# A layer-norm's variances and the V product moved to other slots, a 32-row mask and split FFN input products

### What is the reference?

```python
def attn_layer(x, Wqkv, qs, ksc, Wo):
    q, k, v = split(x @ Wqkv, 3)                 # 16 heads x 64
    q, k = l2norm(q) * qs, l2norm(k) * ksc
    q = q * cos * scale + rotate_half(q) * sin * scale
    k = k * cos / scale + rotate_half(k) * sin / scale
    # windows of 32 queries, 64 keys: the window before and its own
    mask = (it < jb) | (it > jb + 32) | (jb == -1)
    sim = where(mask, -max, einsum('bhwie,bhwje->bhwij', bq, bk2) * 8.0)
    out = einsum('bhwij,bhwje->bhwie', softmax(sim), bv2)
    return out @ Wo

def ffn_layer(x, g, bln, W1, b1, W2, b2):
    mu, var = x.mean(-1), ((x - mu) ** 2).mean(-1)
    xn = (x - mu) / sqrt(var + 1e-05) * g + bln
    a, gate = split(xn @ W1 + b1, 2)             # 341 + 341
    return a * gelu(gate) @ W2 + b2

for i in range(6):
    x = attn_layer(shift_tokens(x), ...) + x
    x = ffn_layer(shift_tokens(x), ...) + x
```

### What does the change do?

- V of tile s is computed in slot s instead of s+1. Vw gets two buffers, and its windows are fetched when the scores of the same tile are done, not of the next; the staging tile Vs and the rotated tile rotA go from two buffers to one.
- The norm's variances are taken at the end of the slot that centres, with centring right behind the scores and epsilon at the end of VectorE's slot.
- The mask, added by two matmuls of a 128 x 128 identity, is added by eight of 32 x 32.
- The FFN's input products go from one float32 matmul each to three of high and low parts; ScalarE and GpSimd make the parts of weights and activations.
- GpSimd subtracts a weight in two halves, and its norm refinement stands last in its slot instead of ahead of those subtractions; weight loads and conversions move by a slot or two.
- At the start, the all-ones matrix is a column made on the chip, the block mask has a DMA of its own, and one temporary of the first attention lies in Vw's second buffer.

```diff
-        rotA = sb("rotA", [P, 2, 2, 2 * HALF])
+        rotA = sb("rotA", [P, 2, 2 * HALF])
...
-        Vs = sb("Vs", [P, 2, INNER])
-        Vw = sb("Vw", [P, NW, HALF])
+        Vs = sb("Vs", [P, INNER])
+        Vw = sb("Vw", [P, 2, NW, HALF])
...
-        xn = sb("xn", [P, CH])
+        xnh = sb("xnh", [P, CH], F32R)
+        xnl = sb("xnl", [P, CH], F32R)
...
                 sp.wait_ge(v_evac, g + 1)
-                if g:
-                    sp.wait_ge(av_done, g)
+                if g >= 2:
+                    sp.wait_ge(av_done, g - 1)
                 else:
                     sp.wait_ge(l4_out, 3 * CHUNKS)
-                sp.dma_start(v_keep[(t + 1) * P:(t + 2) * P], Vs[:, g % 2]).then_inc(v_kept, 16)
+                sp.dma_start(v_keep[(t + 1) * P:(t + 2) * P], Vs[:]).then_inc(v_kept, 16)
                 sp.wait_ge(v_kept, 16 * (g + 2))
-                sp.wait_ge(s_done, min(g + 2, NT))
+                sp.wait_ge(s_done, g + 1)
                 for r in range(2):
                     rows = bass.AP(v_keep.tensor, ((t + 1) * P - WIN) * INNER + r * HALF,
                                    [[INNER, 2 * WIN], [WIN * INNER, NW], [1, HALF]])
-                    sp.dma_start(Vw[64 * r:64 * r + 64], rows).then_inc(placed, 16)
+                    sp.dma_start(Vw[64 * r:64 * r + 64, g % 2], rows).then_inc(placed[g % 2], 16)
...
-                if more and t == 6:
-                    sp.wait_ge(wlo_done, 3 * l + 4)
+                if more and t == 5:
+                    sp.wait_ge(wlo_done, 6 * l + 8)
                     qk_weights(l + 1, 1)
-                if more and t == 10:
-                    sp.wait_ge(wlo_done, 3 * l + 5)
+                if more and t == 9:
+                    sp.wait_ge(wlo_done, 6 * l + 10)
                     v_weights(l + 1)
...
-                if l and t == 5:
+                if l and t == 6:
                     sp.wait_ge(a_done, NB * CHUNKS * l)
                     sp.wait_ge(hm_done, NB * CHUNKS * l)
                     ffn_in_weights(l)
-                if l and t == 6:
+                if l and t == 7:
                     sp.wait_ge(f_done, CHUNKS * l)
                     sp.wait_ge(xout_done, CHUNKS * l)
                     ffn_out_weights(l)
...
-            def weights_low(l, i):
+            def weights_low(l, i, h):
 
                 pool.wait_ge(whi_done, 3 * l + i + 1)
                 w = wqk[:, l % 2, i] if i < 2 else wv[:, l % 2]
-                gp.tensor_tensor(w[:, 1, :], raw(l, i), w[:, 0, :].bitcast(F32), ALU.subtract).then_inc(wlo_done, 1)
+                at = slice(h * HALF, h * HALF + HALF)
+                gp.tensor_tensor(w[:, 1, at], raw(l, i)[:, at], w[:, 0, at].bitcast(F32), ALU.subtract).then_inc(wlo_done, 1)
...
+            def ffn_weights_low(l):
+                pool.wait_ge(w1hi_done, l + 1)
+                gp.tensor_tensor(w1l[:], w1[:], w1h[:].bitcast(F32), ALU.subtract).then_inc(w1lo_done, 1)
+
+            def xn_low(c):
+                pool.wait_ge(aff_done, c + 1)
+                gp.tensor_tensor(xnl[:], ln_sqr[:], xnh[:].bitcast(F32), ALU.subtract).then_inc(xnl_done, 1)
...
                     scale(s, 1)
+                if s + 1 < NT:
+                    add(s + 1, 0)
+                if k == 0 and 0 <= c - 2 < NC:
+                    xn_low(c - 2)
+                if 0 < l < DEPTH and u == 8:
+                    ffn_weights_low(l)
                 if k == 1 and c + 1 < NC:
                     x_low(c + 1)
-                if s + 1 < NT:
-                    add(s + 1, 0)
-                    newton_step(s + 1)
-                l, u = s // TILES, s % TILES
-                if l + 1 < DEPTH and u in (7, 11, 15):
-                    weights_low(l + 1, u // 4 - 1)
+                if l + 1 < DEPTH and 4 <= u < 14 and u % 4 < 2:
+                    weights_low(l + 1, u // 4 - 1, u % 4)
                 if s >= TILES - 5 and (s - (TILES - 5)) % TILES < TPB and (s - (TILES - 5)) // TILES + 1 < DEPTH:
                     table((s - (TILES - 5)) // TILES + 1, (s - (TILES - 5)) % TILES)
+                if s + 1 < NT:
+                    newton_step(s + 1)
...
-                if g >= 2:
-                    act.wait_ge(v_kept, 16 * g)
-                ac.activation(Vs[:, g % 2], ps[:, 4:6, :].rearrange("p a n -> p (a n)"), ACT.Copy).then_inc(v_evac, 1)
+                if g:
+                    act.wait_ge(v_kept, 16 * (g + 1))
+                ac.activation(Vs[:], ps[:, 4:6, :].rearrange("p a n -> p (a n)"), ACT.Copy).then_inc(v_evac, 1)
...
-                    act.wait_ge(var_done, c)
+                    act.wait_ge(xnl_done, c)
                 ac.activation(ln_sqr[:], ps[:, 7, :], ACT.Square).then_inc(lsq_done, 1)
 
+            def ffn_weights_high(l):
+                act.wait_ge(s_win, 64 * (l + 1))
+                ac.activation(w1h[:], w1[:], ACT.Copy).then_inc(w1hi_done, 1)
+
             def affine(c):
-                if c % CHUNKS == 0:
-                    act.wait_ge(s_win, 64 * (c // CHUNKS + 1))
                 act.wait_ge(lnm_done, c + 1)
-                ac.activation(xn[:], xn[:], ACT.Identity, bias=lnb[:], scale=lng[:]).then_inc(aff_done, 1)
+                ac.activation(xnh[:], ln_sqr[:], ACT.Identity, bias=lnb[:], scale=lng[:])
+                ac.activation(ln_sqr[:], ln_sqr[:], ACT.Identity, bias=lnb[:], scale=lng[:]).then_inc(aff_done, 1)
...
-                if 0 <= s - 1 < NT:
-                    evac_v(s - 1)
+                if s < NT:
+                    evac_v(s)
                 if s < NT:
                     inverse_guess(s)
                 if 0 <= s - 3 < NT:
                     evac_o(s - 3)
                 if k == 1 and c + 1 < NC:
                     x_high(c + 1)
-                if 0 <= s - 2 < NT:
-                    evac_p(s - 2)
                 if k == 0 and late:
                     centred_copy(c - 2)
                     centred_square(c - 2)
+                if 0 <= s - 2 < NT:
+                    evac_p(s - 2)
                 if 0 <= s - 1 < NT:
                     exp_bank(s - 1)
                 l, u = s // TILES, s % TILES
-                if l + 1 < DEPTH and u in (6, 10, 14):
-                    weights_high(l + 1, (u - 6) // 4)
+                if 0 < l < DEPTH and u == 8:
+                    ffn_weights_high(l)
+                if l + 1 < DEPTH and u in (4, 8, 12):
+                    weights_high(l + 1, u // 4 - 1)
...
             def products(g, h):
                 dve.wait_ge(sq_done[h], g + 1)
-                if g >= 2:
-                    dve.wait_ge(t_done[h], g - 1)
                 if g:
+                    dve.wait_ge(t_done[h], g)
                     dve.wait_ge(add_done[h], g)
                 t, j = g % TILES, g % TPB
                 if h == 0 and t < TPB:
                     dve.wait_ge(tab_done, TPB * (g // TILES) + j + 1)
                 tab = rot_tab[:, j]
                 qk = ps[:, 0:2, :].rearrange("p a (h d) -> p a h d", d=HD)
-                ve.tensor_tensor(rotA[:, g % 2, h, :].rearrange("p (a h d) -> p a h d", a=2, d=HD), qk,
+                ve.tensor_tensor(rotA[:, h, :].rearrange("p (a h d) -> p a h d", a=2, d=HD), qk,
...
-                ve.tensor_tensor(xn[:], ps[:, 7, :], ln_xc[:], ALU.mult).then_inc(lnm_done, 1)
+                ve.tensor_tensor(ln_sqr[:], ps[:, 7, :], ln_xc[:], ALU.mult).then_inc(lnm_done, 1)
...
-                if k == 1 and late:
-                    ln_eps(c - 2)
...
+                if k == 0 and late:
+                    ln_eps(c - 2)
...
-                for e in range(2):
-
-                    mm(ps[:, 2 + e, :], ident_b[:], mask[:, 0 if first else 1, :].unsqueeze(1).broadcast_to([P, PAIRS, 2 * WIN]),
-                       stop=False, skip_group_check=True)
+                for w in range(NW):
+                    for e in range(2):
+                        r = WIN * ((w + e) % NW)
+                        mm(ps[WIN * w:WIN * w + WIN, 2 + e, :], ident_b[r:r + WIN, r:r + WIN],
+                           mask[r:r + WIN, 0 if first and w == 0 else 1, :].unsqueeze(1).broadcast_to([WIN, PAIRS, 2 * WIN]),
+                           stop=False, skip_group_check=True)
...
             def v(g):
                 l, c = g // TILES, g // TPC
                 if g % TILES == 0:
-                    pe.wait_ge(wlo_done, 3 * l + 3)
-                pe.wait_ge(t_evac[1], g + 1)
+                    pe.wait_ge(wlo_done, 6 * l + 6)
+                if g:
+                    pe.wait_ge(t_evac[1], g)
                 for h in range(2):
                     ins = split_mm(ps[:, 4 + h, :], x_hl[:, c % 2], (g % TPC) * P, wv[:, l % 2], h * HALF)
                 ins.then_inc(v_done, 1)
 
             def prob_transposes(g):
-                pe.wait_ge(v_evac, min(g + 2, NT))
+                pe.wait_ge(v_evac, min(g + 3, NT))
...
-                pe.wait_ge(placed, PLACED * (g + 1))
+                pe.wait_ge(placed[g % 2], PLACED * (g // 2 + 1))
...
+            def ffn_in(m, h):
+
```

(83 more changed lines are left out.)

6 lines of the change are left out of this document (3 added, 3 removed).

### Where does the old version spend its time?

One profiled execution on the slowest core, in us unless ns is written; L12 is line 12 of the kernel. 1 busy time (PEld: TensorE's weight loads), 2 busy tenths in 40 slices (PEclk: granted clock), 3 DMA queues, 4 the chain that ended last, 5 costly groups with the idle time before them and its releaser, 6 DMA issues.

```text
span 1916.4 us, 74333 instructions
## 1 busy us (share of the span) xinstructions
PE 1674.8 (87%) x33124; PEld 1324.2 (69%) x33124; DVE 1325.7 (69%) x1586; ACT 1135.4 (59%) x2212; POOL 1055.6 (55%) x899
## 2 busy tenths in 40 slices
PE   6658889989889999988899989899898888999976
PEld 5346677777677777767677777777677776777753
DVE  3646667767767777767777767777777767777732
ACT  3235566665666665665665665665666655666642
POOL 3245566566566565555665564664665665665510
PEclk8778899999999999999999999999999999999998
DMA  3003444343344343353443443442453433343340
GB/s 109 34 11 77 106 123 109 86 108 90 94 123 105 101 109 96 89 132 85 109 99 87 108 119 89 113 106 79 104 126 94 120 86 91 90 113 94 87 111 22
DMA packets 95438, 183.66 MB, mean 96 GB/s; under 512 B 10024, under 2 KB 29440, under 8 KB 95104
## 3 DMA queue, kind: packets, MB, share of 16 engines
q1 hardware_dynamic: 95120, 178.91, 36.6%
HBM read 126.45 MB, written 52.56 MB: 93 GB/s over the span
## 4 chain that ended last, share of the span: by engine, by line
PE 49%; DMA 15%; issue 12%; ACT 9%; POOL 8%; DVE 6%; SPq 1%; POOLq 0%; DVEq 0%; ACTq 0%
PE ps L818 36%; DMA Vw<-v_keep 13%; PE ps L821 12%; ACT sq L434 3%; DVE rotB L684 2%; POOL rotA L327 2%; POOL rotA L346 2%; DVE nrm L690 2%; ACT prob L461 2%; ACT gl L514 1%; POOL wqk L310 1%; DMA v_keep<-Vs 1%; ACT L509 1%; SPq L235 1%; POOL ln_r L351 1%
## 5 line engine op out<-in xcount | busy, mean ns | idle before, releaser
L327 POOL TENSOR_TENSOR rotA<-rotA,rotB 128x1024 f32<-128x1024 f32 x192 | 455.6, 2373 | 310.6 <-DVE rotB L684 310.5
L818 PE MATMUL ps<-wqk,x_hl 128*128 128x512 f32 x1152 | 358.2, 449 | 18.7 <-DVE rotB L684 16.2
L346 POOL TENSOR_TENSOR rotA<-rotA,rinv 128x1024 f32<-128x1024 f32 x192 | 365.4, 1903 | 9.8
L690 DVE TENSOR_REDUCE nrm<-sq 128x16 f32<-128x1024 f32 x192 | 233.1, 1214 | 164.4 <-ACT sq L434 164.4
L680 DVE TENSOR_TENSOR rotA<-ps,rot_tab 128x1024 f32<-128x1024 f32 x192 | 234.5, 1221 | 124.7 <-ACT sq L434 124.4
L434 ACT ACTIVATE sq<-ps 128x1024 f32<-128x1024 f32 x192 | 196.9, 1026 | 199.7 <-PE ps L818 199.4
L450 ACT ACTIVATE qT<-ps 128x512 f32<-128x512 f32 x192 | 114.7, 598 | 305.2 <-PE ps L821 305.2
L818 PEld LDWEIGHTS ps<-wqk,x_hl 128*128 128x128 f32 x1152 | 222.8, 203 | 96.9 <-issue 40.2
L821 PE MATMUL ps<-mats,rotA 128*128 128x128 f32 x1552 | 226.6, 292 | 31.5 <-ACT kT L451 15.7
L818 PE MATMUL ps<-Vw,PT 64*32 64x64 f32 x12288 | 152.4, 231 | 94.4 <-DMA Vw<-v_keep 47.3
L821 PEld LDWEIGHTS ps<-mats,rotA 128*128 128x128 f32 x1552 | 187.7, 150 | 66.6 <-issue 30.6
(11 more groups left out here) (124 smaller groups left out, 2422.8 us busy)
## 6 DMA issues: line engine op xcount, KB each, us to landing
Vw<-v_keep SPq DMA_DIRECT2D x192, 512.0 KB, 6.7
v_keep<-Vs SPq DMA_DIRECT2D x96, 512.0 KB, 3.2
rot_tab<-in_c_rot SPq DMA_DIRECT2D x48, 128.0 KB, 6.4
w_raw<-in_c_wqk SPq DMA_DIRECT2D x11, 512.0 KB, 7.5
wo<-in_c_wo SPq DMA_DIRECT2D x6, 512.0 KB, 7.2
w_raw<-in_c_wv SPq DMA_DIRECT2D x5, 512.0 KB, 7.2
w<-in_c_w SPq DMA_DIRECT2D x6, 342.0 KB
kT<-in_L_attn_x SPq DMA_DIRECT2D x4, 256.0 KB, 4.3
```

Source lines behind the costliest of these rows:

```text
L327: gp.tensor_tensor(rotA[:, g % 2, h, :], rotA[:, g % 2, h, :], rotB[:, h, :], ALU.add).then_inc(add_done[h], 1)
L346: gp.tensor_tensor(qk, qk, rinv[:, h, :].unsqueeze(2).broadcast_to([P, HEADS, HD]), ALU.mult).then_inc(scaled[h], 1)
L690: ve.tensor_reduce(nrm[:, h, :], sq[:].rearrange("p (a d) -> p a d", d=HD), AX.X, ALU.add).then_inc(nrm_done[h], 1)
L818: return te.matmul(o, lhsT, rhs, start=start, stop=stop, **kw)
```

### What were the times without the change?

| | before |
|---|---|
| median of 3 runs | 1915.12 us (1909.03 to 1919.72) |
| profiled execution | 1918.23 us, span 1916.4 us |
| TensorE matmul busy | 1674.8 us, 87% |
| VectorE busy | 1325.7 us, 69% |
| ScalarE busy | 1135.4 us, 59% |
| GpSimd busy | 1055.6 us, 55% |
| DMA | 183.66 MB, mean 96 GB/s |
| mean granted TensorE clock | 0.95 of full speed |

### What happened to the run time?

Change in run time: -2.8%.

| | before | after |
|---|---|---|
| median of 4 runs | 1917.42 us (1909.03 to 1921.34) | 1864.92 us (1855.06 to 1865.02) |
| span of the profiled execution | 1916.4 us | 1863.2 us |
| TensorE matmul busy | 1674.8 us | 1635.5 us |
| VectorE, ScalarE, GpSimd busy | 1325.7, 1135.4, 1055.6 us | 1332.0, 1156.5, 1105.3 us |
| mean granted TensorE clock | 0.950 | 0.959 |

The ratio is 0.9719 with a 95% interval of 0.9672 to 0.9766: 52.5 us faster, inside the range that was forecast.

A forecast was written before the change was run, and what follows sets the result against it. The prediction took TensorE to bound the layer loop, about 90% busy in most slices. Its terms, -80 - 10 + 6 + 20, made about -64 us: 1851 us, range 1812 to 1900.

The forecast's parts named there:

- the terms for the windows: TensorE's wait for the V windows' DMA: V one slot earlier with a second Vw buffer removes nearly all of 47.3 us.
- GpSimd's order: GpSimd's weight subtractions move from ahead of the next scaling into its idle time: about 10 us gained.
- the wait for the inverse deviations: TensorE's wait behind GpSimd's power: centring, squares and variances in one slot remove 25 of 31.7 us.
- the mask saves 10 us: Eight 32-row mask matmuls overlap, saving perhaps 0.1 us a tile, 10 us in all, or costing as much.
- the FFN products: FFN input products on TensorE: three split matmuls in place of one float matmul cost 6 us more.
- what other waits take back: With TensorE denser, rotary products, evacuations and instruction issue take back some 20 us.
- The rival that it named: V's single staging tile loses 72 us and the mask costs 10 us, ending at 1943 us; slower had chance 0.10.

### Why was the prediction right, and which of its steps were wrong?

**The main cause.** The gain comes from V's move (V of a tile is computed one slot earlier, and its windows have two buffers) and, for a smaller part, from GpSimd's new order (the refinement of the norms behind the weight subtractions, which are made in halves). The kernel with these two, but with the norm, the mask and the FFN products as before, took 1825.06 us, 0.9534 of the kernel before (0.9506 to 0.9561), about 90 us less; the whole change took 0.9719. So these two carry the whole gain and some 35 us more (0.0185 of 1916 us), and the three other parts together cost that. With GpSimd's old order as well, V's move alone took 1867.07 us, 0.9743 (0.9671 to 0.9815); in it the first slot of each layer grew by 20 us in all, since V, now early, waits there for weights that the old order makes late. So V's move is worth 49 us as measured and about 69 us without that loss (an estimate), and the new order about 21 us besides. With V's slot alone put back in the changed kernel, nothing of the gain was left (1918.31 us, 0.9999).

**The forecast time** was 1851 us, the measured 1864.92 us. Sign, size and range held; three of the terms did not. That the time came within 14 us is partly luck, since two misses cancel: the terms for the windows and for GpSimd's order add up to 57 us, and these two parts gave about 90; the terms for norm, mask and FFN products add up to 29 us of gain (25 + 10 - 6), and these three cost 35.

**Right: the windows' wait goes.** 47.3 us of TensorE's waits before, none after. It went in every kernel that had two window buffers. But the second buffer is not enough: with it and V in its old slot, the store of V and the fetch of the windows go out 3 us apart in place of 7 us, and TensorE loses nearly as much again without a named wait (97.7 us of issue against 58.3 us). As a share of the time before, the changed kernel took 1.0201 with slot and buffers both put back, 0.9999 with the slot alone and 0.9719 with neither, so more than half of the step's worth was in the slot, which the prediction took for a mere means to fetch early. (The first of these has waits for weights of its own, which make the buffers' share look larger than it is.)

**Wrong: what removes the wait for the inverse deviations.** The prediction gave 25 us of the 31.7 us to centring, squares and variances in one slot. With the norm put back where it was, this wait was 3.9 us, 2.7 of them at the end of the program where every kernel has them, and the kernel took 1849.2 us, no slower. In the kernel before, the other 29.0 us stood only in slots with s % 16 of 9, 13 and 1, and the power that they wait for is made in the slots 8, 12 and 0, on GpSimd right behind the subtractions of weights that close its slots 7, 11 and 15. GpSimd's timeline there:

```profile
905.96 0.25 POOL L338 TENSOR_TENSOR rinv<-newt,rinv 128x32 f32<-128x32 f32 x1
906.17 2.36 POOL L310 TENSOR_TENSOR wqk<-w_raw,wqk 128x1024 fp32r<-128x1024 f32 x1
908.48 0.73 POOL L316 TENSOR_TENSOR rot_tab<-rot_tab,scales 128x256 f32<-128x256 f32 x1
909.17 1.90 POOL L346 TENSOR_TENSOR rotA<-rotA,rinv 128x1024 f32<-128x1024 f32 x1
...
913.35 1.03 POOL L351 TENSOR_TENSOR ln_r<-ln_ve,minus_half 128x4 f32<-128x4 f32 x1
```

The refined inverse norms are ready at 906.2 us, the scaling starts at 909.2 us because 3.0 us of weight and table work stand between them, and the power (ln_r) comes that much later. With GpSimd's old order on top of V's move, and the norm in its old place, the wait was 24.4 us, 21.6 of them in the slots 9 and 13, and these slots grew by 21 us. The prediction had the move of these subtractions as a step of its own and counted 10 us: it is worth about 21 us, about 30 us if the slots 1 behave like the other two (an estimate: they could not be put back with V early). No run had GpSimd's old order with the norm in its new place, so that the norm's move would have removed the wait by itself is not excluded; with the new order it had nothing left to remove.

**Wrong: the mask saves 10 us.** The step was to add the mask by eight matmuls of 32 rows in place of two full ones. They do overlap as forecast (0.33 us a tile from start to start, 0.52 us before). With the two full matmuls back the kernel took 1839.81 us, 0.9632 against 0.9719, so the small ones cost about 17 us; the intervals (0.9578 to 0.9687 and 0.9672 to 0.9766) overlap slightly. The first twelve slots bear it out, 190 to 192 us in three kernels with the full mask against 203 to 205 us in three with the small one, all with early V. In the slots 12 to 94, 7.8 us of the 15.5 us saved are given back by longer transposes ahead of the mask, and the waits for issue after 300 us are 41.6 us in place of 29.6 us. The Trainium skill, "TensorEngine Tiling (Array Packing)", section "Theoretical Speedup", gives as the theoretical most up to 16 times where both dimensions of the matmuls are small. The trace agrees that they overlap: one behind another, at 0.26 us each (half of the 0.52 us of two full ones, an estimate), eight would take 2.1 us, and they took 0.33 us. Against the two full ones that is 0.19 us less, and the kernel was no faster for it.

**Right within its size: the FFN products.** Three matmuls of high and low parts in place of one float matmul were forecast to cost 6 us; the products take 90.5 us in 83 slots either way, and with the float ones back the kernel took 0.9708 against 0.9719, no difference. The Q and K products win 9 us on TensorE with the split ones (258.0 against 267.2 us), and idle time takes it back: it is 16.4 us more with them.

**Mis-sized: what other waits take back.** 76 us of named waits were removed (47.3 + 29.0), and TensorE's time without matmuls (span less busy) fell by only 14 us, from 241.6 to 227.7 us. The prediction gave back 20 us, it was 62. Most of the excess came with the three parts that cost time: from slot 12 to 94 TensorE was idle for 136.7 us before, 82.8 us with V's move and GpSimd's order alone, and 122.3 us with the whole change. The largest piece stands in slots with s % 4 = 2: these became 0.6 us longer (17.95 against 17.38 us) while the others became 0.6, 1.3 and 1.3 us shorter. There ScalarE has two table loads and three gelus ahead of the evacuations, and TensorE waited 28.4 us for the evacuation of K and 14.8 us for a gelu, where there were 14.4 us for the former and none for the latter. V's move with GpSimd's order, without the three other parts, left 20.3 and none. The wait for the gelu (12 to 15 us) stands in every kernel with split FFN products and in none with float ones, so it comes with the split.

**Missed: the clock.** Close to half of the gain, 25.4 of the 53.7 us in the steady part (slots 12 to 94), is time that was lost to a lower granted clock before and not after (39.1 us before, 13.7 us after; the sum over windows of 5 us of one less the granted clock, times 5 us). The granted clock fell 22 times in this stretch before and 10 times after. Of the 22 falls, 16 came shortly after a halt of TensorE for issue (that is, for nothing that the profile names), 5 after the wait for the inverse deviations and 1 after one for the evacuation of K, each taken as the longest pause shortly before; none came after the wait for the windows. Of TensorE's 20 pauses of 2 us or more, 15 were soon followed by a fall. One such event in the kernel before, TensorE's timeline and then the windows from 952 to 960 us (the third last number is the granted clock):

```profile
951.59 1.19 PE L818 MATMUL ps<-Vw,PT 64*32 64x64 f32 x99 [0.47 <-DVE gl L753]
955.12 0.45 PE L818 MATMUL ps<-Vw,PT 64*32 64x64 f32 x29 [2.34 <-issue]
955.50 1.91 PE L821 MATMUL ps<-mats,rotA 128*128 128x128 f32 x8
957.07 2.53 PE L818 MATMUL ps<-wqk,x_hl 128*128 128x512 f32 x6
```

```profile
952.00:954.00 2.00, 0.78 (x75) 0.63 (x66) 2.00 (x3) 0.25 (x1) 0.12 (x1) 1.00 0.04 8
954.00:956.00 2.00, 0.88 (x32) 0.78 (x32) 1.25 (x2) 0.00 (x0) 2.00 (x1) 0.90 0.00 0
956.00:958.00 2.00, 2.00 (x9) 1.88 (x8) 0.90 (x1) 0.55 (x2) 0.23 (x1) 0.50 0.67 256
958.00:960.00 2.00, 2.00 (x8) 1.55 (x7) 0.00 (x0) 0.90 (x3) 0.00 (x0) 0.75 0.04 14
```

The attention product stops in its middle for 2.34 us; when TensorE is busy again, the clock is at 0.50, the lower of its two levels (1.2 of 2.4 GHz), and the transposes take 1.57 us from start to start and the Q and K products 2.37, where the same two groups took 1.09 (without a wait of 0.32) and 1.49 us one slot earlier. So a stall of 2.34 us cost 3.7 us. The Trainium skill, "TensorE: Matmul & The Clock Gate", section "Part 1: The HAM clock gate", says the array's clock is set by how busy TensorE has been; the trace agrees with its two levels. The prediction priced waits at their own length.

**The rival that it named** was a loss of 72 us at V's single staging tile. It did not come: ScalarE's waits for the store are 6.3 us in the whole change, and 10.4 us in the kernel with V's move and the three other parts put back.

**What the halts for issue are, and what is still open.** The halts in the middle of the attention product cannot be a semaphore's, as the code waits only ahead of its first matmul. In the kernel before, the data queue drained at 951 us and one single instruction transfer follows at 952.4 us; the halt is from 952.8 to 955.1 us. The DMA view from 950 to 956 us, GB/s in 40 slices of 0.15 us:

```profile
GB/s 205 130 123 75 55 48 7 0 0 0 0 0 0 0 0 0 109 0 0 0 0 0 0 0 0 0 0 0 0 0 0 0 0 0 0 0 0 0 0 0
...
q8 instruction: 1, 0.02, 1.4%
```

That is no single case. After 300 us, TensorE's halts for issue of more than 0.4 us ended 1.1 to 1.7 us after the end of a transfer on this queue in 33 of 33 cases before, 33 of 34 after and 47 of 48 with V's slot alone put back; of all starts of a group of matmuls only 12 to 13% lie so. So, by their timing, these halts are TensorE waiting for its own instructions. The Trainium skill, "Runtime: NRT & Kernel Launch", section "Instruction fetch mechanics", has instructions fetched by DMA in blocks of 16 KiB, 256 instructions, and calls the cost mostly hidden. The trace agrees with the block (262 transfers of 16 KiB before, for 66,248 instructions of TensorE), but not with the cost: these halts add up to 57.5 us before, 37.6 us after and 82.4 us with V's slot put back.

Why a block comes late is open. Windows in flight during the product are not needed for it: in the kernel before they had landed ahead of all 83 products from slot 12 to 94, and the halts in its middle were 41.6 us. They may add to it: with V late and two buffers they were in flight at the start of 78 of 83, and the halts were 42.9 us; in the whole change at 31 of 83, with 16.8 us. No run isolated it. Whether the mask's 1,152 instructions cost time in this way is open too.

### What carries over to other kernels?

A wait that a profile names at one engine may be made by whatever stands ahead of its releaser in that engine's order: look at which slots have the wait, since those (here 9, 13 and 1 of 16, the slots of a side job on GpSimd) name the cause. When several changes come as one, undo each alone and then several together: here two parts gave the whole gain and hid that the other three cost 35 us. Price a stall of TensorE that is followed by a lower clock at more than its length (3.7 us for one of 2.34 us), and count a shorter matmul only together with its neighbours and the instructions that it adds.

### What did the hardware show that was not expected?

- After a halt of 2.34 us TensorE ran at 0.50 of its clock through most of the next 4 us. 34 of the 5-us windows of the steady part were below 0.97 before, 12 after, 4 to 7 in the kernels with the norm, the mask, the FFN products or all three put back.
- After 300 us a group of 128 small matmuls (1.48 us) stopped in its middle for up to 2.7 us in a quarter of the slots before (22 of 88), with nothing named as releaser: 41.6 us before, 16.8 us after, 42.9 us when V's store and the windows' fetch stood close together. Of TensorE's 115 halts for issue over 0.4 us in these three kernels, 113 ended 1.1 to 1.7 us after a 16 KiB instruction transfer.
- Eight 32 x 32 matmuls of 512 columns took 0.33 us from start to start, two 128 x 128 ones 0.52 us; float transposes ahead of the small ones took 0.97 us and ahead of the full ones 0.87 us.
